# Node and last stages reordered, table rows stored two blocks at a time, in a graph network kernel

**Profile.** The page is one execution under the profiler, slowest core; times in us unless marked ns, Lnnn a source line. Parts: engine busy times, 40 slices in busy tenths (PEclk is TensorE's granted clock), DMA queues, the critical chain, the costliest instruction groups (busy, mean ns, idle before and its releaser), DMA issues. The chain is left out here.

```text
span 13873.1 us, 38117 instructions
## 1 busy us (share of the span) xinstructions
PE 1183.7 (9%) x4902; PEld 616.1 (4%) x4902; DVE 6580.7 (47%) x6162; ACT 2201.6 (16%) x1913; POOL 10186.8 (73%) x9774
## 2 busy tenths in 40 slices
PE   6000000100000000000000000030000000000001
PEld 2000000000000000000000000030000000000001
DVE  4666666666666666666666666551111111111113
ACT  4111111111111111111111111032222222222221
POOL 2777777777777777777777777737777777777776
PEclk9555555555555555555555555555555555555555
DMA  9333333333333333333333333312111111111111
GB/s 374 99 94 94 94 94 92 91 94 94 94 95 94 94 94 94 94 95 94 94 94 94 94 94 94 87 39 51 46 46 47 47 47 47 47 47 47 47 47 41
DMA packets 457192, 1168.46 MB, mean 84 GB/s; under 512 B 189459, under 2 KB 192819, under 8 KB 444099
## 3 DMA queue, kind: packets, MB, share of 16 engines
q0 software_dynamic: 356304, 723.97, 21.1%
q1 hardware_dynamic: 63490, 235.98, 4.6%
q10 hardware_dynamic: 37376, 208.28, 3.9%
HBM read 837.51 MB, written 330.02 MB: 84 GB/s over the span
## 5 line engine op out<-in xcount | busy, mean ns | idle before, releaser
L884 POOL DMA_INDIRECT gd<-table,idx_d x3125 | 3394.4, 1086 | 991.7 <-issue 991.7
L1157 POOL DMA_INDIRECT gy<-ytab,idx x3125 | 3212.7, 1028 | 1194.5 <-issue 1134.5
L881 POOL DMA_INDIRECT gs<-table,idx_s x3125 | 3335.4, 1067 | 1016.9 <-issue 1016.9
L1192 DVE TENSOR_TENSOR_SCAN run<-keep,add 128x1664 f32<-128x1664 f32 (+1 forms) x126 | 453.2, 3597 | 3460.1 <-ACT add L1222 3460.1
L917 DVE TENSOR_TENSOR lo<-banks,digit 128x3200 bf16<-128x3200 f32 x125 | 436.5, 3492 | 2248.1 <-issue 1692.6
L1115 PE MATMUL banks<-hi,lo 128*128 128x392 bf16 x3125 | 801.4, 435 | 7870.0 <-issue 7155.0
L917 DVE TENSOR_TENSOR hi<-banks,digit 128x9800 bf16<-128x9800 f32 x125 | 1294.5, 10356 | 0.0
L1073 ACT ACTIVATE banks<-banks 128x1600 f32<-128x1600 f32 (+1 forms) x126 | 186.2, 1477 | 4366.1 <-issue 4167.8
L1222 ACT COPY add<-gy 128x1600 f32<-128x1600 f32 (+1 forms) x126 | 400.8, 3181 | 2797.7 <-DMA gy<-ytab,idx 2797.7
L1115 PEld LDWEIGHTS banks<-hi,lo 128*128 128x128 bf16 x3125 | 380.7, 125 | 8290.7 <-issue 7482.8
L955 DVE TENSOR_TENSOR gs<-banks,gs 128x4800 f32<-128x4800 f32 (+1 forms) x126 | 643.6, 5108 | 0.0
(11 more groups left out here) (196 smaller groups left out, 3032.4 us busy)
## 6 DMA issues: line engine op xcount, KB each, us to landing
table<-rows SPq DMA_DIRECT2D x98, 1152.0 KB, 7.4
sums<-rowbuf ACTq DMA_DIRECT2D x124, 825.0 KB
ef<-in_edge_attr_dram SPq DMA_DIRECT2D x125, 800.0 KB
sums<-rowbuf ACTq DMA_DIRECT2D x124, 800.0 KB
gs<-table,idx_s POOLq DMA_INDIRECT x3125
gd<-table,idx_d POOLq DMA_INDIRECT x3125
gy<-ytab,idx POOLq DMA_INDIRECT x3125
out_dram<-y_m SPq DMA_DIRECT2D x13, 224.0 KB
```

The source lines that it names most:

```text
L881: pool.indirect_dma_start(out=gs[:, s, g, :], out_offset=None, in_=table_vec, in_offset=bass.IndirectOffsetOnAxis(ap=idx_s[:, s, g:g + 1], ...
L884: pool.indirect_dma_start(out=gd[:, s, g, :], out_offset=None, in_=table_vec, in_offset=bass.IndirectOffsetOnAxis(ap=idx_d[:, s, g:g + 1], ...
L1157: pool.indirect_dma_start(out=gy[:, s, g, :], out_offset=None, in_=ytab, in_offset=bass.IndirectOffsetOnAxis(ap=idx[:, s, g:g + 1], axis=0 ...
L1192: nc.vector.tensor_tensor_scan(run_t.rearrange("p w t -> p (w t)"), keep_t.rearrange("p w t -> p (w t)"), add_t.rearrange("p w t -> p (w t)"),
```

**Old kernel.**

- median of 3 runs: 13874.49 us
- the profiled execution's own time: 13874.92 us
- its span in the trace: 13873.1 us
- busy: GpSimd (POOL), VectorE (DVE), ScalarE (ACT), TensorE (PE): 73%, 47%, 16%, 9%
- first and last start of a table store: 11.1 and 297.0 us
- first gather of the edge stage: 306.7 us
- first gather of the last stage: 13696.75 us

**Task.**

```python
# layer 0: attention over relations
h_proj = einsum('nd,rde->rne', h, relation_weight)          # 32 relations
att = sum(h_proj[etype, src] * tanh(h_proj[etype, dst] + efeat), -1)
a = segment_softmax(att, dst)
h_nb = segment_sum(h[src] * a[:, None], dst)
out = leaky_relu((h + h_nb) @ res_w1.T) + leaky_relu(h * h_nb @ res_w2.T)
x = layernorm(x + out)
# layer 1: mean over edges, weighted by the source's out-degree
rst = segment_sum((x / out_deg[:, None])[src], dst) / in_deg[:, None]
x = layernorm(x + rst)
```

**Modification.** Table stage: six slots in place of four, and every second block issues one store that covers two blocks; a slot is free when its pair's store has landed. Node stage: the maxima of turn i+1 are computed by VectorE after the residual of turn i-1 and before its variance; ScalarE takes carry and rows of turn i+1 before the transposed copies of turn i and computes the exponentials of turn i+1 at the end of its turn; one set of table loads (`load_exp`) is gone; TensorE computes the carries of turn i+1 ahead of the transposes of turn i; `near` moves from the banks of the carry to the banks of the transposes. Last stage: GpSimd reads its indices from `node_end` directly, has four slots for rows in place of two, and waits for `rows_used`; the loops of GpSimd and VectorE are unrolled.

```diff
@@ -56,20 +56,6 @@
         self.engine.wait_ge(self.sem, self.base + self.n)


-def node_gathers(pool, pool_past, link_sem, idx, rows, rows_in, table):
-
-    def gather(g, s):
-        pool.wait_ge(link_sem, g + 1)
-        pool.sem_inc(pool_past, 1)
-        for b in range(GB):
-            pool.indirect_dma_start(out=rows[:, s, b, :], out_offset=None, in_=table,
-                                    in_offset=bass.IndirectOffsetOnAxis(ap=idx[:, s, b:b + 1], axis=0)).then_inc(rows_in[s], 16)
-
-    with pool.Fori(0, GROUPS // 2) as i:
-        gather(2 * i, 0)
-        gather(2 * i + 1, 1)
-
-
 def wide_of(v, n=D):
     return v.unsqueeze(2).to_broadcast([P, v.shape[1], n])

...
@@ -202,7 +190,7 @@

                 def neighbours(i, g, n):
                     nb, at = n * GB, slice(g * GB, (g + n) * GB)
-                    near, own, den_n = in_banks(ps_c, n, RW), carry[:, 0:nb, :], den[:, 0:nb]
+                    near, own, den_n = in_banks(ps_near, n, RW), carry[:, 0:nb, :], den[:, 0:nb]
                     dve.wait_ge(ex_done, i + 1)
                     link.then(nc.vector.tensor_tensor(ex[:, 0, 0:nb], ex[:, 0, 0:nb], valid[:, at], ALU.mult))
                     nc.vector.tensor_tensor(near[:, :, :, 0:W], by_group(rows[:, 0:nb, 0:W], n), wide_by_group(ex[:, 0, 0:nb], n, W), ALU.mult)
@@ -247,12 +235,15 @@
                         dve.wait_ge(y_out[i % 2], 16 * (i // 2))
                     nc.vector.tensor_tensor(y[:, i % 2, 0:nb, :], z[:, 0:nb, :], wide_of(stat[:, 1, 0:nb]), ALU.mult).then_inc(y_ready, 1)

+                maxima(0, *turns[0])
                 for i in range(ALL + 1):
                     if i < ALL:
-                        maxima(i, *turns[i])
                         neighbours(i, *turns[i])
                     if i:
                         residual(i - 1, *turns[i - 1])
+                    if i + 1 < ALL:
+                        maxima(i + 1, *turns[i + 1])
+                    if i:
                         variance(i - 1, *turns[i - 1])
                         normed(i - 1, *turns[i - 1])

@@ -282,11 +273,6 @@
                         act.wait_ge(sqrt_set, i - 1)
                     nc.scalar.activation(spare[:, 0:1], eps[:, :], ACT.Sqrt).then_inc(sqrt_set, 1)

...
                 rows_of(0)
+                exps(0, *turns[0])
                 for i in range(ALL + 1):
-                    if i < ALL:
-                        exps(i, *turns[i])
-                    if 0 < i < ALL:
-                        load_sqrt(i)
                     if i:
                         g, n = turns[i - 1]
                         for j in range(n):
                             leaky(g + j, j)
                     if i >= 2:
                         normal_x(i - 2, *turns[i - 2])
+                    if i + 1 < ALL:
+                        act.wait_ge(both_ready, i + 1)
+                        rows_of(i + 1)
                     if i < ALL:
                         g, n = turns[i]
                         for j in range(n):
@@ -338,10 +324,9 @@
                     if i:
                         squares(i - 1, *turns[i - 1])
                         deviations(i - 1, *turns[i - 1])
-                    if 0 < i < ALL - 1:
-                        load_exp(i)
                     if i + 1 < ALL:
-                        rows_of(i + 1)
+                        exps(i + 1, *turns[i + 1])
+                        load_sqrt(i + 1)
                 normal_x(ALL - 1, *turns[ALL - 1])

             @block.tensor
@@ -386,10 +371,11 @@

                 carries(0)
                 for i, (g, n) in enumerate(turns):
+                    if i + 1 < ALL:
+                        pe.wait_ge(carry_ready, i + 1)
+                        carries(i + 1)
                     for j in range(n):
                         transposes(g + j, j, i)
-                    if i + 1 < ALL:
-                        carries(i + 1)
                     for j in range(n):
                         products(g + j, j, i)

@@ -398,8 +384,8 @@


     with ExitStack() as c:
...
             @block.gpsimd
             def _(pool):
-                node_gathers(pool, pool_past, staged, idx, rows, rows_in, sums1)
+                for g in range(GROUPS):
+                    if g >= DEEP:
+                        pool.wait_ge(rows_used, g - DEEP + 1)
+                    pool.sem_inc(pool_past, 1)
+                    for b in range(GB):
+                        at = g * GB + b
+                        pool.indirect_dma_start(
+                            out=rows[:, g % DEEP, b, :], out_offset=None, in_=sums1,
+                            in_offset=bass.IndirectOffsetOnAxis(ap=node_end[:, at:at + 1], axis=0)).then_inc(rows_in[g % DEEP], 16)

             @block.vector
             def _(dve):
                 link = Steps(dve, vstep)
...
+                def residual(g, s, i):
                     at = bass.ds(g * GB, GB)
-                    dve.wait_ge(rows_in[s], 16 * GB * (i + 1))
-                    link.then(nc.vector.tensor_tensor(z[:, s, :, :], rows[:, s, :, :], wide_of(ps_valid[:, at]), ALU.mult))
-                    if not last:
-                        stage(g + 2, s)
+                    dve.wait_ge(rows_in[g % DEEP], 16 * GB * (g // DEEP + 1))
+                    nc.vector.tensor_tensor(z[:, s, :, :], rows[:, g % DEEP, :, :], wide_of(ps_valid[:, at]), ALU.mult).then_inc(rows_used, 1)
+                    dve.wait_ge(rows_used, g + 1)
                     dve.wait_ge(carry_mm, g + 1)
                     zp = ps_c[s][:, :, :]
                     link.then(nc.vector.tensor_tensor(zp, z[:, s, :, :], zp, ALU.add))
@@ -474,28 +462,26 @@
                     link.then(nc.vector.tensor_scalar(stat[:, s, 0, :], stat[:, s, 0, :], 1.0 / D, None, ALU.mult))
                     nc.vector.tensor_tensor(zp, zp, wide_of(stat[:, s, 0, :]), ALU.subtract).then_inc(centred, 1)

...
+                for i in range(GROUPS // 2):
+                    pair(i)

             @block.scalar
             def _(act):
@@ -603,9 +589,10 @@


         with ExitStack() as c1:
-            SLOTS = 4
+            SLOTS = 6
+            HALF = SLOTS // 2
             POOL_DUP, ACT_DUP = 1, 1
-            FIRST, RQ = 4, R // 8
+            FIRST, RQ = SLOTS, R // 8
             xs = sb(c1, "x_by_part", [P, NB, D])
             w_all = sb(c1, "w_all", [P, RQ, 4, D])
             rows = sb(c1, "rows", [P, SLOTS, RQ, 9 * D])
...
@@ -666,15 +653,17 @@
                         sp.dma_start(head_next[0:P - 1, :], dst[T:E].rearrange("(p t) -> p t", p=P - 1)[:, 0:1]).then_inc(idx_in, 16)

                     def store(b, s, i):
+                        if s % 2 == 0:
+                            return
                         sp.wait_ge(dup_ready, b + 1)
                         for k in range(4):
                             sp.wait_ge(taken[k], b + 1)
-                        sp.dma_start(table_by_part[:, bass.ds(b, 1), :],
-                                     rows[:, s:s + 1, :, :].rearrange("p o r c -> p o (r c)")).then_inc(stored[s], 16)
+                        sp.dma_start(table_by_part[:, bass.ds(b - 1, 2), :],
+                                     rows[:, s - 1:s + 1, :, :].rearrange("p o r c -> p o (r c)")).then_inc(stored[s // 2], 16)

                     each_block(sp, store, False)
-                    for s in range(SLOTS):
-                        sp.wait_ge(stored[s], 16 * len(range(s, NB, SLOTS)))
+                    for k in range(HALF):
+                        sp.wait_ge(stored[k], 16 * len(range(2 * k, NB, SLOTS)))
                     sp.wait_ge(idx_in, 64)

                 @block.gpsimd
@@ -690,7 +679,7 @@
                         pool.sem_inc(pool_past, 1)
                         pool.tensor_copy(xb[:, :, :], xs[:, bass.ds(b, 1), :].to_broadcast([P, 2, D])).then_inc(xb_ready, 1)
                         if later(i):
-                            pool.wait_ge(stored[s], 16 * i)
+                            pool.wait_ge(stored[s // 2], 16 * i)
                         pool.sem_inc(pool_past, 1)
                         pool.tensor_copy(rows[:, s, RQ - POOL_DUP:RQ, 4 * D:5 * D],
                                          xs[:, bass.ds(b, 1), :].to_broadcast([P, POOL_DUP, D])).then_inc(dup_ready, 1)
@@ -733,7 +722,7 @@
                 def take_out(engine, copy, k, b, s, i):
                     engine.wait_ge(proj_ready[k], b + 1)
                     if later(i):
-                        engine.wait_ge(stored[s], 16 * i)
+                        engine.wait_ge(stored[s // 2], 16 * i)
                     q0, e0 = k // 2 * RQ // 2, k % 2 * 5 * D
                     copy(rows[:, s, q0:q0 + RQ // 2, e0:e0 + 4 * D],
                          ps_p[k][:, :].rearrange("p (q e) -> p q e", e=4 * D)).then_inc(taken[k], 1)
```

More of the change, by code:

```diff
@@ L100, in attention_nodes @@
         eps = sb(c, "eps", [P, 1])
-        spare = sb(c, "spare", [P, 2])
+        spare = sb(c, "spare", [P, 1])
         rstd = sb(c, "rstd", [P, PB])
@@ L106, in attention_nodes @@
```

(49 more changed lines are left out.)

**Predicted.** The edge stages, paced by GpSimd's gather issue, hold most of the time and stay, so a fraction of a per cent at best. 13874 + 3 - 21 - 31 = 13825 us; predicted 13827, range 13798 to 13862.

**Outcome.** Run time stayed within half a per cent, up by 0.15%.

| | before | after |
|---|---|---|
| median of 40 runs each | 13882.72 us | 13901.42 us |
| ratio, 95% interval | | 1.0015 [1.001, 1.002] |
| profiled execution, its own time | 13874.92 us | 13896.39 us |
| start to first gather of the edge stage | 306.7 us | 302.6 us |
| from there to the last gather of that stage | 8723.9 | 8723.9 |

The kernel became 19 us slower, where 47 us less were forecast. (The 40 runs of the kernel before have a median 8 us above that of its first three; the comparison goes by the 40.) The stage lengths are read from the start times in the two traces: the node stage lost 12 us and the last stage 23; the table stage gained 4 us. The end of the edge stage was 10 us shorter, in code that the change doesn't touch.

What follows compares the result with a forecast made beforehand.

Steps and rivals of the forecast that it cites:

- 3 us more in the table stage: Table stage: the first store, at 11.1 us, must wait for a second block, adding 3 us, with nothing taken off.
- 21 less in the node stage: Node stage: the new order hides about 3.5 us in each of six turns, 21 us less.
- 31 less in the last stage: Last stage: an unnamed stall of about 30 us remains, VectorE's unrolled pairs of 15 us follow, 31 us less.
- The step that failed in the last stage: Last stage: of VectorE's 63.6 us wait at one addition, only the first stall, about 30 us, was expected to remain.
- one stall of 30 us: Last stage: the first unnamed stall of VectorE, about 30 us, was expected to remain after the change.
- The forecast that GpSimd would leave the chain: Last stage: with four slots and indices read in place, 122 us of issue plus 16 us tail, 138 for 177.
- The step that failed in the node stage: Node stage: VectorE's short waits for ScalarE were to be hidden by the new order, about 3.5 us a turn.
- the stores are bound by their bytes: Table stage: held by its stores' bytes at 412 GB/s; storing two blocks in one transfer writes the same bytes.
- The rival named in the prediction: Last stage: first-run code under gathers stalls, 98 us for 76; node stage gains nothing; 13899 us, no separate chance given.

**Why the prediction was wrong.**

**The forecast** was 13827 us, 47 us less: 3 us more in the table stage, 21 less in the node stage, 31 less in the last stage (these add up to 49 less, 13825 us; the last line says 13827). The kernel became 19 us slower (13901.42 against 13882.72, ratio 1.0015 [1.001, 1.002]).

**The main cause.** When GpSimd has issued indirect gathers for some 10 us or more, and for 14 to 15 us after the last one (25 after the 4.3 ms of gathers of an edge stage), matmuls complete late for the engine that waits for them: the 28 small matmul instructions of the last stage's first pair of groups, which are recorded within 6 us, take 50 us. Both reordered stages wait for such matmuls on their critical path, and the change made these waits longer: from 66.9 to 96.4 us on VectorE in the last stage, and from 80.4 to 92.5 us on ScalarE in the node stage (all waits for TensorE's results there). That gathers cause the lateness is shown by experiment for the last stage: with plain transfers on the sync queue in place of the gathers, and the same TensorE and VectorE code, it took 112 us in place of 201 (one run). For the node stage the cause is read from the trace (matmul starts spread from 0.2 to 2.8 us while gathers were issued, semaphores up to 36 us late) and what the new order costs is measured: with the node stage put back alone it took 209.0 us in place of 225.8.

**The step that failed in the last stage** was the reading of VectorE's 63.6 us of unnamed idle time. The prediction took one stall of 30 us as fixed and let the others go, with unrolled code and free-running gathers. They were waits for late matmuls, and gathers that run on more continuously make more matmuls late: before the change three of seven pairs of groups got their matmuls within 0.02 us, as GpSimd's pauses fell shortly before them. Measured after it: five stalls of 31.7, 22.9, 10.9, 5.7 and 16.4 us where one of 30 was forecast. With the last stage put back alone it took 174.0 us, and the kernel was level with the one before (0.9999 [0.999, 1.0008]). The forecast that GpSimd would leave the chain, 138 us for the stage, needed a VectorE that keeps up; GpSimd waited for it instead, and still stood idle 76.0 us (78.8 before).

**How much is depth.** With two slots in place of four, all else as changed, the stage took 190.2 us in place of 200.7. So 10 of the 23 us come from gathering further ahead. What the remaining 13 us (16 against the 174.0 us of the stage put back) come from, the unrolled loops, the indices read in place, or only how the matmuls fall into GpSimd's pauses, wasn't told apart.

**The step that failed in the node stage** was the gain of 3.5 us a turn from VectorE's short waits for ScalarE. It had no term for TensorE, and it was too large even without one: in the last two turns between maxima, where all but one group of matmuls came on time, the new order saved 1.0 and 0.9 us. While gathers were issued it cost: a turn took 26.3 us, not 18.8. The next turn's carries, 28 matmul instructions, used to stand between a turn's transposes and its products; now they follow right behind the products, and the products' semaphores rose 4.3 to 10.7 us late, where they had been at most 0.9 us late after the first turn. ScalarE's first step of the following turn waits for those products. That this place in TensorE's order is what makes them late is read from the trace; no run moves it alone.

**The table stage** was mis-sized in sign: 302.6 us against 306.7, 4 us less, where 3 more were forecast. That the stores are bound by their bytes held as far as it goes: there was no large gain. The seven other profiles with this table stage have 302.9 to 303.3 us. The end of the edge stage is 10 us shorter in all of them too (82.8 to 83.5 us against 92.4); no run explains why.

**The rival named in the prediction,** that the stalls come with code that runs for the first time, gave the right side, and its 13899 us came near by luck: 22 us more in the last stage (23 measured), none in the node stage (12 measured), and 3 more in the table stage, where 4 fewer there and 10 fewer at the end of the edge stage were measured. Its reason fails for the waits at the addition. TensorE runs the last stage's matmuls in the same loop before and after. In the kernel before, the first pass of VectorE's loop got its matmuls within 0.02 us, and passes of code that had run already waited 9.9 and 10.6 us. That unrolled VectorE code under gathers costs something of its own isn't excluded.

**What stays open.** What is slowed is counted per instruction: one matmul of 448 columns per group in place of seven of 64 (2 instructions in place of 14) took the first pair's wait of 31.7 us away, and all of these waits from 96.4 to 10.1 us. The cost moves on: with few or no matmuls in the stage VectorE's own instructions start 0.70 or 1.40 us apart and the stage takes 182 to 183 us. 98 more ScalarE copies cost 3 us, but none of them ran in a slow stretch, so whether ScalarE is slowed too stays open. Whether matmuls execute late or only report late isn't told apart here; the recorded end of a matmul can't tell. The Trainium skill says in "Perfetto Trace Analysis" (Summary: the profiler window per engine type) that this end is estimated; the trace agrees, since a recorded end can lie 45 us ahead of the semaphore. The Trainium skill's "SBUF — State Buffer" (two separate sides) says that TensorE's and ScalarE's ports never wait on anyone. That bears on a port as the cause for the matmuls and speaks against it; no run here tested it. The Trainium skill's "NOTIFIC — the notification-queue block" (Overflow: three behaviours, one of which stalls the engine) says that when a ring of event records is full, one of three settings stalls the engine that writes them; no run here shows whether it did. The traces do lose semaphore events where gathers run: of the 123 that the matmuls of the first edge stage should leave, the trace of the kernel before has some 30. That the recording of events takes part in the lateness is a rival that no run tests.

**What to carry to other kernels.**

Where GpSimd gathers for longer than some 10 us without a pause, count each small fp32 matmul instruction on the critical path at up to 1.8 to 2.8 us and not at its busy time (an estimate, from 28 instructions in 50 us and from starts 2.8 us apart). Put few wide matmuls there rather than many small ones: in the last stage that took 201 us down to 182, and no further, as VectorE was slowed in its turn. An idle wait whose releaser the profile can't name should be matched with the semaphore it waits for before it is called fixed: here it was TensorE, recorded as done 45 us earlier. Letting an engine run further ahead is a gain only if what it does doesn't slow the engine that sets the pace.

**What the runs showed of the hardware.**

- With gathers going, a matmul with its weight load of 128x128 took 2.8 us from start to start in the node stage in place of 0.2; the first 28 matmul instructions in the last stage took 50 to 51 us whether GpSimd gathered all that time or stopped 15 us before. In the edge stage a chunk's 25 matmuls report some 50 us after their recorded end in the kernel after, without cost that a run shows, as GpSimd's gathers set the pace there.
- A pause doesn't end the lateness at once: in the kernel after, 7 gathers ended at 13764 us and the last transfer at 13765.3, and the semaphore rose at 13777.67. It doesn't begin at once either: in the kernel before, matmuls 13 us into a stretch of gathers were 0.01 us late, and those 25 us into it 4.8; in the kernel after, a group 10 us into one was 0.2 us late and the next, 3 us later, 12.0. In the run with plain loads, 24 us after the last gather of the second edge stage (4.3 ms of gathering), the first matmuls' semaphore still rose 7.8 us late.
- The slow spacing moves from TensorE to VectorE when TensorE has little to do: with few or no matmuls in the last stage VectorE's instructions of 0.63 us started 0.70 or 1.40 us apart.
